# Attention kernel: value products in single column tiles, diagonal in three steps, and the maxima's transposes paired with them

### What does this kernel compute?

```
q_lat  = einsum('bthd,hdl->bthl', x @ Wq.T, q_to_latent)
logits = einsum('bthl,bsl->bhts', q_lat, x @ Wk_down.T) / sqrt(64)
attn   = softmax(where(causal, logits, -1e30))
heads  = einsum('bhtl,hld->bthd', attn @ (x @ Wv_down.T), v_up)
x = layernorm(x + heads.reshape(b, t, 128) @ Wout.T)
x = layernorm(x + e4m3(x) @ e4m3(weight).T + bias)
```

### What does the change do?

Value products are issued for one tile per slot (`value_tile`) instead of four tiles every fourth slot. The diagonal of a unit is done in three slots: the single product of the fourth diagonal tile moves into the second step, into the array columns that are free there, and accumulates in another place of the same bank (`o_more`); ScalarE copies that place out too (`more_sums`), and `turn_sums` adds it in. The third step leaves columns 32 to 63 free, and where a fitting unit is found (`HOST`) the turn of a later unit's maxima is issued right behind that step into those columns (`TURN_ROW` 32 instead of 96); other units keep their own place for it. The row-max tiles are issued one per slot (two in some odd slots while the lead grows) instead of two in every second slot, and the lead of the max tiles over the score tiles grows from (14, 20, 24, 28) to (16, 20, 28, 36) slots by chunk; the ring of split maxima grows from 4 to 8 units. The first step of a diagonal, which waits for the mask, stands two slots earlier than the diagonal batch stood (one slot earlier in the first chunk for the first of three heads).

```diff
     MAX_ROW = 96
     MAXED = MAX_ROW + PARTS
+    TURN_ROW = 32
     VW = 32
     SUM = 3 * D
...
     F = [sum(SIZE[:u]) for u in range(NU + 1)]
     NT = F[NU]
     UNIT_OF = [u for u in range(NU) for _ in range(SIZE[u])]
-    BATCH = BC
     TRIPLETS = [(c, t) for c in range(NC) for t in range(6)]
     LAST_UNIT = [c * H + min(3 * t + 2, H - 1) for c, t in TRIPLETS]
-    S_RING, T_RING, Q_RING, P_RING, M_RING = 4, 3, 12, 16, 4
-    LEAD = (14, 20, 24, 28)
     LAG = 6
+    VALUES_END = [F[u + 1] - 1 + LAG + (c == 0 and h % 3 == 0) for u, (c, h) in enumerate(UNITS)]
+    S_RING, T_RING, Q_RING, P_RING, M_RING = 4, 3, 12, 16, 8
+    LEAD = (16, 20, 28, 36)
     START = -3
...
     for g in range(START, 0):
         S_UP_TO[g] = F[g - START + 1]
     for g in range(NT):
-        S_UP_TO[g] = min(NT, max(S_UP_TO[g - 1], (g + 1 + LEAD[UNITS[UNIT_OF[g]][0]]) // 2 * 2))
+        S_UP_TO[g] = min(NT, max(S_UP_TO[g - 1], min(g + 1 + LEAD[UNITS[UNIT_OF[g]][0]], S_UP_TO[g - 1] + 1 + g % 2)))
     ENDING = 40
     for g in range(NT, NT + ENDING):
         S_UP_TO[g] = NT
...
     S_LAST_AT = [min(g for g in SLOTS if S_UP_TO[g] >= F[u + 1]) for u in range(NU)]
     SPLIT_AT = [g if g < 0 else g + 4 for g in S_LAST_AT]
-    TURN_AT = {min(S_LAST_AT[u] + 9, F[u] - 1): u for u in range(NU)}
-    assert len(TURN_AT) == NU
+    DIAGONAL = 3
+    HOST, TURN_AT = {}, {}
+    for u in range(NU):
+        hosts = [w for w in range(NU) if w not in HOST and S_LAST_AT[u] + 8 <= VALUES_END[w] <= F[u] - 3]
+        if hosts:
+            HOST[hosts[-1]] = u
+        else:
+            TURN_AT[min(S_LAST_AT[u] + 9, F[u] - 1)] = u
+    COPY_MAX_AT = {**TURN_AT, **{VALUES_END[w]: u for w, u in HOST.items()}}
+    assert len(COPY_MAX_AT) == NU and [COPY_MAX_AT[g] for g in sorted(COPY_MAX_AT)] == list(range(NU))
     REDUCED = []
     for u, (c, h) in enumerate(UNITS):
...
             REDUCED.append((REDUCED[F[u] - 1] if u else 0) + (k // 2 + 1 if k < BC * c else 2 * c + k - BC * c + 1))
-    PV_AT = {BATCH * n + BATCH - 1 + LAG: n for n in range(NT // BATCH)}
-    SUMS_AT = [F[u + 1] - 1 + LAG for u in LAST_UNIT]
+    VALUE_SLOT = [F[u] + LAG + (max(j, 2 + j // 2) if h % 3 == 0 else j) for u, (c, h) in enumerate(UNITS) for j in range(SIZE[u])]
+    DIAGONAL_AT = {VALUES_END[u] - DIAGONAL + 1 + n: (u, n) for u in range(NU) for n in range(DIAGONAL)}
+    SUMS_AT = [VALUES_END[u] for u in LAST_UNIT]
     COPY_SUMS_AT = {g + 1: n for n, g in enumerate(SUMS_AT)}
     TURN_SUMS_AT = {g + 4: n for n, g in enumerate(SUMS_AT)}
     INVERT_AT = {g + 6: n for n, g in enumerate(SUMS_AT)}
...
         if 0 <= g < NT:
             BANK_T[g] = len(BANKS)
             BANKS.append(("t", g))
-        if g in TURN_AT:
-            BANK_M[TURN_AT[g]] = len(BANKS)
-            BANKS.append(("m", TURN_AT[g]))
+        if g in COPY_MAX_AT:
+            BANK_M[COPY_MAX_AT[g]] = len(BANKS)
+            BANKS.append(("m", COPY_MAX_AT[g]))
         if g in PROJECT_AT:
             BANK_PROJECT[PROJECT_AT[g]] = len(BANKS)
             BANKS.append(("p", PROJECT_AT[g]))
...
         v_head = sb("v_head", [BT, 4, NB, VW])
         probs = sb("probs", [BT, (P_RING + 1) * CW])
         sums = sb("sums", [BT, 2, BT])
+        more_sums = sb("more_sums", [VW, 2, BT])
         turned = sb("turned", [BT, 2, BT])
         inverse = sb("inverse", [BT, 2, BC, 3])
         heads_q = sb("heads_q", [BT, 2, BC, E])
...
         s_all = ctx.enter_context(nc.psum_tensor("s_all", [BT, S_RING * CW], f32))
         t_bank = [ctx.enter_context(nc.psum_tensor(f"t_bank{n}", [BT, CW], f32)) for n in range(T_RING)]
         o_bank = ctx.enter_context(nc.psum_tensor("o_bank", [BT, CW], f32))
+        o_sums = o_bank[:, 0:BT]
+        o_more = o_bank[0:VW, BT:2 * BT]
         s_bank = [s_all[:, n * CW:(n + 1) * CW] for n in range(S_RING)]
         q_dram = nc.dram_tensor("q_parts_dram", [NC, PARTS, D, H, CW], bf16, kind="Internal").ap()
...
                 s, b = v_slot(h), h % 3
                 pool.wait_ge(values_copied, c + 1)
                 if v_before(u) is not None:
-                    pool.wait_ge(p_used, F[v_before(u) + 1] // BATCH)
+                    pool.wait_ge(p_used, F[v_before(u) + 1])
                 n = BC * (c + 1)
                 pool.tensor_copy(v_head[:, s, 0:n, b * D:(b + 1) * D], v_all[:, 0:n, h * D:(h + 1) * D]).then_inc(v_ready, 1)
...
                 o = max(k - SIZE[u] + BC, 0) * BT
                 p = g % P_RING * CW
                 if g >= P_RING:
-                    act.wait_ge(p_used, (g - P_RING) // BATCH + 1)
+                    act.wait_ge(p_used, g - P_RING + 1)
                 act.wait_ge(t_ready, g + 1)
                 act.activation(probs[:, p + o:p + CW], t_bank[BANK_T[g] % T_RING][:, o:CW], ACT.Exp).then_inc(t_exped, 1)
             def copy_sums(n):
-                act.wait_ge(p_used, F[LAST_UNIT[n] + 1] // BATCH)
+                act.wait_ge(p_used, F[LAST_UNIT[n] + 1])
                 if n >= 2:
                     act.wait_ge(sums_turned, n - 1)
-                act.activation(sums[:, n % 2, :], o_bank[:, 0:BT], ACT.Copy).then_inc(sums_copied, 1)
+                act.activation(more_sums[:, n % 2, :], o_more, ACT.Copy).then_inc(sums_copied, 1)
+                act.activation(sums[:, n % 2, :], o_sums, ACT.Copy).then_inc(sums_copied, 1)
             def take_sums(n):
                 act.wait_ge(sums_turned, n + 1)
...
             def copy_max(u):
                 act.wait_ge(max_turned, u + 1)
-                rows = slice(MAX_ROW, MAXED)
-                act.activation(q_aug[rows, u % Q_RING, :], t_bank[BANK_M[u] % T_RING][rows, :], ACT.Copy).then_inc(max_copied, 1)
+                act.activation(q_aug[MAX_ROW:MAXED, u % Q_RING, :], t_bank[BANK_M[u] % T_RING][TURN_ROW:TURN_ROW + PARTS, :], ACT.Copy).then_inc(max_copied, 1)
             def copy_heads(c):
                 act.wait_ge(heads_turned, c + 1)
...
             for g in SLOTS:
                 if 0 <= g < NT:
                     exp_tile(g)
-                if g in TURN_AT:
-                    copy_max(TURN_AT[g])
+                if g in COPY_MAX_AT:
+                    copy_max(COPY_MAX_AT[g])
                 if g in VALUES_AT:
                     copy_values(VALUES_AT[g])
                 if g in PROJECT_AT:
...
                                    q_aug[0:MAXED, u % Q_RING, o:CW], start=True, stop=True)
                 mm.then_inc(t_ready, 1)
-            def value_batch(n):
-                u = UNIT_OF[n * BATCH]
+            def value_piece(g, q, to, start, stop):
+                u = UNIT_OF[g]
+                p = g % P_RING * CW + q * BT
+                return pe.matmul(to, v_head[:, v_slot(UNITS[u][1]), g - F[u], :], probs[:, p:p + BT], start=start, stop=stop)
+            def own_piece(g, q):
+                u = UNIT_OF[g]
                 c, h = UNITS[u]
-                first, last = n * BATCH == F[u], (n + 1) * BATCH == F[u + 1]
-                if first:
-                    pe.wait_ge(v_ready, u + 1)
-                    if h % 3 == 0:
-                        pe.wait_ge(sums_copied, c * 6 + h // 3)
-                pe.wait_ge(t_exped, (n + 1) * BATCH)
-                if last:
+                j = g - F[u]
+                return value_piece(g, q, o_sums[q * VW:(q + 1) * VW, :], j == 0 and h % 3 == 0,
+                                   q > 0 and j == BC * c + min(q, BC - 2) and (h % 3 == 2 or h == H - 1))
+            def begin_values(u):
+                c, h = UNITS[u]
+                n = c * 6 + h // 3
+                pe.wait_ge(v_ready, u + 1)
+                if h % 3 == 0:
+                    pe.wait_ge(sums_copied, 2 * n)
+            def value_tile(g):
+                if g == F[UNIT_OF[g]]:
+                    begin_values(UNIT_OF[g])
+                pe.wait_ge(t_exped, g + 1)
+                for q in range(BC):
+                    mm = own_piece(g, q)
+                mm.then_inc(p_used, 1)
+            def value_diagonal(u, step):
+                c, h = UNITS[u]
+                d = F[u] + BC * c
+                if step == 0:
+                    if c == 0:
+                        begin_values(u)
                     pe.wait_ge(masked, u + 1)
-                for g in range(n * BATCH, (n + 1) * BATCH):
-                    j = g - F[u]
-                    for q in range(max(j - BC * c, 0), BC):
-                        p = g % P_RING * CW + q * BT
-                        mm = pe.matmul(o_bank[q * VW:(q + 1) * VW, 0:BT], v_head[:, v_slot(h), j, :], probs[:, p:p + BT],
-                                       start=j == 0 and h % 3 == 0,
-                                       stop=j == BC * c + q and (h % 3 == 2 or h == H - 1))
-                mm.then_inc(p_used, 1)
+                for q in range(step, BC):
+                    mm = own_piece(d + step, q)
+                if step == 1:
+                    value_piece(d + BC - 1, BC - 1, o_more, False, h % 3 == 2 or h == H - 1)
+                if step == DIAGONAL - 1:
```

(26 more changed lines are left out.)

### Where does the old version spend its time?

How to read it: one execution, slowest core, us unless ns; L and a number is a source line. 1 busy time by engine, 2 the same in 40 slices (tenths; PEclk the granted TensorE clock), 3 DMA queues, 4 the chain that set the end, 5 groups by cost and what they waited for, 6 DMA issues and landing times.

```text
span 507.5 us, 25236 instructions
## 1 busy us (share of the span) xinstructions
PE 460.7 (91%) x10756; PEld 302.6 (60%) x10756; DVE 385.8 (76%) x836; ACT 370.4 (73%) x794; POOL 186.8 (37%) x517
## 2 busy tenths in 40 slices
PE   5598888999999999999999998999999999999971
PEld 1356664666666656666666665666665666665650
DVE  4465687779788886887988888879798888888307
ACT  3176675778888767878787786777878878778863
POOL 6246774554867222172431212123525121111201
PEclk9589998999999999999999999999999999999996
DMA  4471111002212020020100101000100000000000
GB/s 138 142 184 51 49 50 49 23 16 80 56 39 70 25 49 3 3 50 3 50 26 3 49 5 46 7 3 4 49 4 5 23 3 3 4 3 3 4 3 21
DMA packets 10575, 17.73 MB, mean 35 GB/s; under 512 B 1488, under 2 KB 7008, under 8 KB 10464
## 3 DMA queue, kind: packets, MB, share of 16 engines
q1 hardware_dynamic: 9776, 15.10, 11.2%
q10 hardware_dynamic: 496, 0.51, 0.4%
q0 software_dynamic: 192, 0.52, 0.4%
HBM read 11.78 MB, written 4.19 MB: 31 GB/s over the span
## 4 chain that ended last, share of the span: by engine, by line
PE 73%; ACT 14%; issue 6%; DVE 3%; DMA 2%; ACTq 1%; SPq 1%; POOL 0%; DVEq 0%
PE o_bank L808 24%; PE t_bank L789 24%; PE s_all L772 19%; ACT probs L633 10%; ACT q_aug L650 2%; PE t_bank L825 2%; PE t_bank L743 2%; ACT sums L639 1%; PE t_bank L752 1%; DMA q2l_sb<-in_q2lT 1%; PE t_bank L844 1%; PE t_bank L833 1%; DMA k_aug<-k_parts_dram 1%; DVE tile_max L1005 0%; DMA k_parts_dram<-k_parts 0%
## 5 line engine op out<-in xcount | busy, mean ns | idle before, releaser
L633 ACT ACTIVATE probs<-t_bank 128x512 f32<-128x512 f32 (+3 forms) x640 | 305.2, 535 | 99.2 <-PE t_bank L789 95.5
L1005 DVE TENSOR_REDUCE tile_max<-s_all 128x2 f32<-128x1024 f32 x192 | 232.7, 1223 | 41.5 <-PE s_all L772 39.5
L789 PE MATMUL t_bank<-q_aug,k_aug 99*32 99x512 bf16 (+3 forms) x2560 | 230.2, 352 | 16.9 <-ACT q_aug L650 9.9
L772 PE MATMUL s_all<-k_aug,q_aug 72*32 72x512 bf16 (+3 forms) x2560 | 199.3, 351 | 7.4 <-DMA k_aug<-k_parts 3.6
L808 PE MATMUL o_bank<-probs,v_head 128*32 128x128 f32 x4352 | 168.8, 273 | 0.6 <-POOL probs L469 0.6
L808 PEld LDWEIGHTS o_bank<-probs,v_head 128*32 128x32 f32 x4352 | 142.9, 109 | 21.8 <-ACT probs L633 0.8
L789 PEld LDWEIGHTS t_bank<-q_aug,k_aug 99*32 99x32 bf16 x2560 | 91.0, 95 | 85.1 <-ACT probs L633 51.1
L1018 DVE CUSTOM_DVE_ANT_0 masked_scores<-s_all,mask 128x128 bf16<-128x128 f32 x192 | 86.4, 489 | 23.4 <-PE s_all L772 17.5
L772 PEld LDWEIGHTS s_all<-k_aug,q_aug 72*32 72x32 bf16 x2560 | 79.2, 97 | 38.3 <-issue 5.1
L469 POOL TENSOR_SCALAR_AFFINE_SELECT probs<-probs 128x512 f32<-128x512 f32 x64 | 40.8, 637 | 155.3 <-ACT probs L633 155.3
L1014 DVE TENSOR_REDUCE tile_max<-s_all 128x1 f32<-128x128 f32 (+1 forms) x64 | 28.7, 485 | 24.0 <-PE s_all L776 23.8
(11 more groups left out here) (113 smaller groups left out, 244.5 us busy)
## 6 DMA issues: line engine op xcount, KB each, us to landing
q_aug<-q_parts_dram SPq DMA_DIRECT2D x15, 288.0 KB
k_aug<-k_parts_dram SPq DMA_DIRECT2D x45, 96.0 KB
q_parts_dram<-q_parts SPq DMA_DIRECT2D x10, 128.0 KB, 3.1
k_parts_dram<-k_parts SPq DMA_DIRECT2D x9, 128.0 KB, 3.0
xT_sb<-in_xT SPq DMA_DIRECT2D x3, 256.0 KB, 3.3
out<-z SPq DMA_DIRECT2D x3, 256.0 KB, 2.4
xT_sb<-in_xT ACTq DMA_DIRECT2D x1, 256.0 KB, 3.4
q_parts_dram<-q_parts POOLq DMA_DIRECT2D x2, 128.0 KB, 2.5
```

The lines of the kernel that those rows point to most:

```text
L633: act.activation(probs[:, p + o:p + CW], t_bank[BANK_T[g] % T_RING][:, o:CW], ACT.Exp).then_inc(t_exped, 1)
L772: mm = pe.matmul(s_bank[i % S_RING][m:m + COL, 0:w], q_aug[0:ROWS, u % Q_RING, r * BT + m:r * BT + m + COL], keys, start=True, stop=c > 0)
L789: mm = pe.matmul(bank[m:m + COL, o:CW], k_aug[0:MAXED, j // BC, h, j % BC * BT + m:j % BC * BT + m + COL], q_aug[0:MAXED, u % Q_RING, o:CW ...
L1005: dve.tensor_reduce(tile_max[:, u % M_RING, r:r + 2, cc], scores, AX.X, ALU.max).then_inc(s_reduced, 1)
```

### What were the times without the change?

| | |
|---|---|
| median of 3 runs | 509.16 us (508.3 to 510.47) |
| profiled execution: its own time, its span | 509.21 us, 507.5 us |
| busy in the span: PE, PEld | 460.7 us (91%), 302.6 us (60%) |
| busy: DVE, ACT, POOL | 385.8 us (76%), 370.4 us (73%), 186.8 us (37%) |
| chain that ended last: PE, ACT, issue, DVE, DMA | 73%, 14%, 6%, 3%, 2% |
| granted TensorE clock, mean | 0.975 |

### What was expected?

TensorE was taken to bound the loop, until VectorE bounds the last chunk. Terms 14 + 16 + 8 - 9 gave about 29 us less: 480 us predicted, range 466 to 500, chance of faster 0.84.

### What happened to the run time?

New time over old: 0.942, so faster.

The changed kernel took 479.65 us (478.81 to 480.0), the kernel before 508.85 us beside it: a ratio of 0.942 (95% interval 0.939 to 0.945), 29 us less.

A forecast was written before the change was run, and what follows sets the result against it.

The forecast's parts named there:

- switches between kinds of product: TensorE's line: 7 more switches in four slots, estimated to cost 5 to 8 us in all.
- second sum: End of each of 24 sums: a second copy and four more small products, costing 2 to 3 us.
- The even order: Score-tile slots: less TensorE waiting for banks ScalarE frees, about 0.1 us over 160 batches, up to 16 us, counted 8.
- the halving: Evenness term: of up to 16 us of TensorE waiting over 160 batches, only half, 8 us, was counted.
- The diagonal step: TensorE's diagonal: one of four steps removed, 0.22 us each over 64 units, 14 us gained.
- The paired turns: Turns of maxima beside the third step: 0.22 to 0.35 us for some nine in ten, 13 to 20 us gained.
- 14% below TensorE: Last chunk: VectorE, busy 42.95 of 50 us against TensorE's 48.98, becomes the bound once TensorE's work shrinks.
- The way to the other side: First diagonal step, waiting for the mask two slots earlier: 0.6 us per unit, 38 us lost, about 518 us; 0.11 slower.

The follow-up runs named there:

- idle second sum: Kernel with four diagonal steps and paired turns (475.81 us) plus, per sum, a second 32-row copy and four small products by zeros: 484.67 us, 0.954.
- new order alone: The changed kernel with four diagonal steps and turns in slots of their own put back, turns still in columns 32 to 63: 476.15 us, 0.937.

### Why the time came out as predicted although the reasons were wrong

The forecast was 480 us and the kernel took 479.65 us, but its sum (14 us for one step less in each unit's diagonal, 16 for turns of maxima hidden beside other products, 8 for even slots, less 9 for switches between kinds of product and a second sum) is right only in total, and that is luck: one term too small and two terms too large came out even. Measured, the order is worth 26 to 28 us, the turns' new columns 3 to 4, the pairing of the turns 0 to 2, and the step with its second sum loses 2 to 4. The main cause of the measured 29 us is one part of the order: the products with the values are issued for one tile per slot instead of four tiles every fourth slot. With that alone and everything else as before, the kernel took 482.34 us, 0.949 of the time before (0.946 to 0.952), 26 us less. With the whole new order, the turns in their new array columns and none of the removed products it took 476.15 us, no more than the change itself.

**How the batch cost time.** TensorE executes in order, and the batch stood for 0.88 us between two score tiles, behind two max tiles in the same slot. ScalarE, which has at most the tiles in three banks to work on, ran dry. Before, its exponentials came in runs of three or four with a gap that ended with a score tile (start, length, idle time ahead in brackets):

```profile
407.68 2.07 ACT L633 ACTIVATE probs<-t_bank 128x512 f32<-128x512 f32 x4 [0.42 <-PE t_bank L789]
410.36 2.07 ACT L633 ACTIVATE probs<-t_bank 128x512 f32<-128x512 f32 x4 [0.61 <-PE t_bank L789]
413.05 1.57 ACT L633 ACTIVATE probs<-t_bank 128x512 f32<-128x512 f32 x3 [0.62 <-PE t_bank L789]
```

and after the change, over a like stretch:

```profile
402.41 3.69 ACT L655 ACTIVATE probs<-t_bank 128x512 f32<-128x512 f32 x6 [0.35 <-PE t_bank L811]
406.13 0.59 ACT L672 ACTIVATE q_aug<-t_bank 3x512 bf16<-3x512 f32 x1
406.74 5.05 ACT L655 ACTIVATE probs<-t_bank 128x512 f32<-128x512 f32 x10
```

Before, ScalarE lost 0.42 to 0.62 us every few tiles; then it was late, the next score tile found its bank still taken, and TensorE waited in turn. With products by tile ScalarE works through 6 and 10 tiles with one copy of the maxima between. Both directions of the wait fall together: ScalarE's idle time for score tiles from 95.5 us to 64.9 us with the products by tile alone and 38.5 us in the change, that of the weight loads of score tiles until an exponential ended from 51.1 us to 1.9 us and 7.3 us. With the removed products and the longer lead, but with batches and the max tiles by two, these were 81.5 and 62.5 us, and the kernel took 499.73 us, 8 us less than before: in the uneven order part of what the removed products free is waited away (the second sum, priced below, takes another part).

**The even order, forecast at 8 us, was worth 26 to 28 us.** It was 26 us with the products by tile alone, and 28 us with the whole new order and the turns in their old columns (479.80 against 508.15 us). The prediction saw this wait, read 0.1 us of it in one stretch of four slots, 16 us over 160 batches, and then counted half, for which it had no row. The stretch itself shows it:

```profile
386.13 0.74 PE L789 MATMUL t_bank<-q_aug,k_aug 99*32 99x512 bf16 x8
...
386.47 0.10 PEld L789 LDWEIGHTS t_bank<-q_aug,k_aug 99*32 99x32 bf16 x4 [0.44 <-ACT probs L633]
...
386.70 0.61 PE L772 MATMUL s_all<-k_aug,q_aug 72*32 72x512 bf16 x8
```

Two score tiles take 0.57 us here, against 0.44 us at the 0.22 us of a step in the batch; the second's weight loads wait for an exponential, and 0.13 us are lost, while the products' row shows no gap. With the products by tile alone, a unit of the last chunk without a sum took 10.09 us instead of 10.60: 0.51 us over four batches, 0.13 us each. Over the run, 26 us are 0.16 us for each batch. So of the 18 us that were missed, the halving is 8, and the rest is that this stretch, read at 0.1 us, stood for a run with a mean of 0.16 us.

Behind it stood TensorE's busy share of 98%, taken for a queue with nothing left in it. Ends of products are modelled in the profile, and a wait can pass as work, as in the rows above; the share was 48.98 us of 50 before and 48.96 us after, at a pace 8% higher. The Trainium skill says in "Perfetto Trace Analysis", in the section "Identifying the Most-Contended Engine", that the busy share of matrix products is not a good measure of how close TensorE is to its limit, because pipelined products look smaller in the trace. These two shares agree that it is no good measure; here it looked too large.

**The diagonal step, forecast at 14 us gained, lost 2 to 4 us.** The change takes each unit's diagonal in three steps instead of four, and pays with a second place of accumulation. With four steps it took 0.937 of the time before instead of 0.942; with the turns in slots of their own, three steps against four were 0.946 against 0.937. The step itself pays: in the last chunk, units without a sum took 9.72 us with it and 9.92 us without, and against a kernel that has its overhead but not its gain (0.954) the change is 1.2 points, 6 us, faster. But the overhead was forecast at 2 to 3 us and costs 8 us: the second copy and the four small products alone took the kernel from 0.937 to 0.954. The second copy costs little: the weight loads of the next head's products waited for one copy already. The end of a sum with four steps:

```profile
426.87 0.41 PEld L817 LDWEIGHTS o_bank<-probs,v_head 128*32 128x32 f32 x16 [0.55 <-issue]
...
427.56 0.43 PE L870 MATMUL t_bank<-ident_f,sums 128*32 128x128 f32 x8
427.78 0.32 PE L793 MATMUL s_all<-k_aug,q_aug 72*32 72x256 bf16 x4
```

and in the changed kernel:

```profile
426.83 0.25 ACT L662 ACTIVATE sums<-o_bank 128x128 f32<-128x128 f32 x1
...
427.15 0.41 PEld L818 LDWEIGHTS o_bank<-probs,v_head 128*32 128x32 f32 x16 [0.66 <-issue]
...
427.84 0.43 PE L872 MATMUL t_bank<-ident_f,sums 128*32 128x128 f32 x8
428.20 0.15 PEld L874 LDWEIGHTS t_bank<-ident_f,more_sums 32*32 32x32 f32 x8 [0.20 <-issue]
...
428.39 0.29 PE L794 MATMUL s_all<-k_aug,q_aug 72*32 72x256 bf16 x4
```

The wait for the copies is 0.66 us instead of 0.55 (the profile names no releaser for it), and the loads start 0.07 us after the second copy ends. The four small products cost more: from the turn of the sum to the next max tile 0.55 us pass instead of 0.22, 0.33 us of the 0.46 us that the idle second sum added to such a unit. Their weight loads sit idle 0.20 us in each of the 24 sums, 4.8 us in all. No wait for another engine is on record there, and the copies had ended 0.9 us earlier. These products use 32 rows of the array, and those on both sides of them 128 and 72; whether that is the reason no run shows.

**The paired turns, forecast at 13 to 20 us, brought 0 to 2 us.** 49 of the 64 turns are paired, not nine in ten. With all of them alone again the kernel took 480.43 us against 479.65 us, and with four steps 476.15 us against 475.81 us, neither clear of noise. In the last chunk, a unit without a sum took 9.77 us with its turn alone and 9.72 us with it paired. A turn alone keeps one column group busy and lets the others run on (the max tile that follows it starts at the same 382.96 us, in the rows at the end), so it was not 0.22 to 0.35 us of TensorE's line. That the turns left the columns in which all four diagonal products of the last queries stand is worth 3 to 4 us (479.80 against 476.15 us, 482.34 against 479.30 us), and that much only likely.

**Why the removed products brought nothing in sum once the slots were even.** From the new order alone to the change, a unit of the last chunk without a sum went from 9.99 to 9.72 us, 0.20 to 0.22 us of it by the step, as its price of 0.22 us says, and 0.05 to 0.07 us by the turn. But a unit with a sum went from 10.53 to 11.16 us: 0.46 us by the second sum, and 0.19 us with the paired turns (10.72 against 10.53 us with four steps). Of three units two gain 0.27 us each, and the third loses 0.63 us.

VectorE, which the prediction put 14% below TensorE, is closer than that once the waits are gone. Its reductions at the start of two units of the changed kernel:

```profile
379.99 7.34 DVE L1059 TENSOR_REDUCE tile_max<-s_all 128x2 f32<-128x1024 f32 x6 [0.29 <-PE s_all L794]
...
389.70 2.36 DVE L1059 TENSOR_REDUCE tile_max<-s_all 128x2 f32<-128x1024 f32 x2 [0.29 <-PE s_all L794]
```

It rests 0.15 us ahead of the first diagonal tile, which starts at 387.48, and 0.29 us ahead of the next unit, 0.44 us of 9.71; its work is 9.27 us, 7% below 9.99 us. That it holds the changed kernel back is argued and not shown: no run took work off it, and the weight loads of max tiles, which wait 26.3 us for it in the change, waited 20.8 us with the new order alone.

**Switches between kinds of product, forecast at 5 to 8 us lost, cost nothing that can be read.** No row showed that price; groups of products of changing kinds start 0.22 us apart, as those of one kind did in the batch (four in 0.88 us).

**The way to the other side did not come.** It was that the diagonal, which waits for the mask two slots earlier, would find GpSimd late and lose 0.6 us per unit. TensorE's weight loads waited for the mask twice in the whole run, 1.7 us.

Left open: how much of the remainder is the longer lead and how much the max tiles one per slot. With batches kept, all the rest of the order and the turns' new columns gave 0.973 together; on top of the value products by tile the lead and the max tiles gave 0.4 to 0.6 points, within the intervals. Open as well is why the turns' columns matter, if they do.

### What carries over to other kernels?

Where an in-order engine feeds another through a short ring of buffers, the longest piece of other work between two of its deliveries can matter more than the sum of its work, as here, where spreading a batch gave 26 us and removing products nothing in sum: spread a batch so that the deliveries come evenly. A busy share of 98% on TensorE is no proof that removed products shorten the run; compare the pace of one unit with the sum of its groups at their closest spacing, and look for weight loads that wait for the consumer. Price what a saved step adds elsewhere, here four small products and a copy where an accumulation ends, from rows of like products in their place and not by their size.

### What did the runs show of the hardware?

Products in different column groups of the array run apart. Around a paired turn in the changed kernel (program order: max tile, third value step, turn, next score tile; TensorE alone):

```profile
384.62 0.39 PE L811 MATMUL t_bank<-q_aug,k_aug 99*32 99x512 bf16 x1
...
384.73 0.22 PE L864 MATMUL t_bank<-ident_b,max_parts 128*3 128x128 bf16 x1
384.79 0.39 PE L811 MATMUL t_bank<-q_aug,k_aug 99*32 99x512 bf16 x3
```

By the starts on record, the first product of the next score tile begins at 384.62, ahead of the last product of the turn at 384.73, which stands before it in the program; the other three follow at 384.79. With the new order alone, where turns stand in slots of their own (program order: turn, max tile), both start at once:

```profile
382.96 0.22 PE L862 MATMUL t_bank<-ident_b,max_parts 128*3 128x128 bf16 x1
...
382.96 0.39 PE L793 MATMUL s_all<-k_aug,q_aug 72*32 72x512 bf16 x1
```

So in these rows a short piece of work that fills one column group alone holds up that group and not the array. The Trainium skill says in "TensorE: Matmul & The Clock Gate", in Part 3 on packing small matmuls, under "The mechanism", that products keep program order in start and end; these records differ from that for column groups, and the measurement decides.

The second surprise is that alternating float32 and bfloat16 products of different contraction length cost no spacing at all: in the changed kernel a max tile, a value step, a score tile and a max tile start at 388.00, 388.22, 388.44 and 388.66.
